# Frequency stage of an FFT token mixer: stacked f16 filter products, spectra turned through DRAM, inverse in 32x64 tiles two units late

## What was changed

In `mix_frequencies`:

- The three f16 products of `h` become two. The rows are stacked to 3 x 35 = 105: the filter spectra are loaded in three copies (`STACK`), so that one product of 105 rows adds high*high, low*high and high*low. `v_mov` and `m_sta` are one tensor each; row factors (`c_rows`) choose high or low part per row block.
- Both forms of H come from TensorE: a product now has 128 moving columns ([-im], [re], [im] in `fwd`, two windows of them) and a pair of products with matrices in columns [M, 0] and [0, M] gives [re, im] and [-im, re] at once. There are 16 chunks of 4 channels with 8 products each, and one copy per chunk.
- `t1` and `t2` go. `mix` is copied to `y_sb`, SP stores it to `y_scratch` in DRAM (1 MB, 512-byte runs), waits for the store, and loads it back as `yt` with frequencies on partitions (2 transfers of 64 partitions, 8 KB runs).
- `inv` is done two units late (`LAG_INV`), all 4 chunks together, by 16 products of 32 rows x 64 weight columns x 512 columns at tile positions (32n, 64c), each accumulating two of them. It needs no zeros.
- `w` is kept in quads of images, so runs are 1 KB: 8 transfers of 128 KB per unit instead of 4 of 256 KB.

Outside: `prepare` stores the filter spectra three times (L274 before) and waits for all three; `z_scratch` gets a row pitch of 2176 floats in place of 2083; `finish` loads `w` for two image pairs at a time (4 MB in place of 2 MB).

```diff
-ZCOLS = NIMG * CH + NK
+ZCOLS = NIMG * CH + STACK
+ZPITCH = 2176
...
-            sp.dma_start(d["z"][:, :, NIMG * CH:ZCOLS], filt_z[:]).then_inc(filt_stored, 16)
+            for copy_of in range(3):
+                at = NIMG * CH + NK * copy_of
+                sp.dma_start(d["z"][:, :, at:at + NK], filt_z[:]).then_inc(filt_stored, 16)
...
-            sp.wait_ge(filt_stored, 16)
+            sp.wait_ge(filt_stored, 48)
...
-PLAN = [("x", 4), ("t1", 4), ("h", 2), ("t2", 2), ("h", 2), ("t2", 2), ("h", 2), ("inv", 2), ("h", 2), ("inv", 2),
-        ("mix", 4)]
-TAIL = ("t1", "t2", "inv")
+PLAN = [("x", 4), ("h", 16), ("inv", 4), ("mix", 4)]
+TAIL = ("inv",)
+LAG_INV = 2
...
             def body(u, slot, use):
...
+                if not known(u, NUNIT - 2, NUNIT - 1):
+                    sp.wait_ge(chunk_ready, chunks_until(u, pos["x", 3]))
+                    after_wait(sp, sp_turn)
+                    load(u + 2, slot)
+                for e in range(2):
+                    sp.wait_ge(saved[e], chunks_until(u, pos["mix", 3], e))
+                after_wait(sp, sp_turn)
+                store_y(slot)
+                if not known(u, 0, 1):
+                    load_inv(u, slot)
+                sp.wait_ge(y_stored[slot], 16 * use)
+                after_wait(sp, sp_turn)
+                load_y(slot)
...
-                        for i in range(8):
-                            for n, (m, v) in enumerate(((0, 0), (0, 1), (1, 0))):
-                                mm = nc.tensor.matmul(bank[:, NF * i:NF * i + NF], m_sta[m][:, 8 * k + i, :],
-                                                      v_mov[v][:], start=(n == 0), stop=(n == 2))
+                        for i in range(4):
+                            e = 4 * k + i
+                            for n in range(2):
+                                mm = nc.tensor.matmul(
+                                    bank[:, 2 * NF * i:2 * NF * i + 2 * NF],
+                                    m_sta[:, 2 * e + 1 - n:2 * e + 3 - n, :].rearrange("k b d -> k (b d)"),
+                                    v_mov[:, NF * (1 - n):NF * (3 - n)], start=(n == 0), stop=(n == 1))
...
-                        mm = nc.tensor.matmul(bank, inv[1 - slot][:, s, :], yt[:, 8 * g:8 * g + 8, s, :],
-                                              start=True, stop=True)
+                        for at in range(4):
+                            bank_free(pe, u, pos["inv", at])
+                        pe.wait_ge(y_loaded[slot], 32 * (use - 1))
+                        pe.wait_ge(inv_loaded[slot], 16 * (use - 1))
+                        for c in range(2):
+                            for r in range(2):
+                                for n in range(4):
+                                    rows = slice(32 * n, 32 * n + 32)
+                                    mm = nc.tensor.matmul(
+                                        ring[64 * c:64 * c + 64, pos["inv", n] % RING, :], inv[slot][rows, r, :],
+                                        yt[slot][rows, 8 * c:8 * c + 8, r, :], start=(r == 0), stop=(r == 1),
+                                        tile_position=(32 * n, 64 * c))
...
-                        copy(hf[:, :, 0, e8], src)
-                        copy(hf[0:CH, :, 1, e8], src[CH:2 * CH], -1.0)
-                        copy(hf[CH:2 * CH, :, 1, e8], src[0:CH]).then_inc(saved[which], 1)
+                        copy(hf[:, :, :, 4 * k:4 * k + 4], bank.rearrange("p (e r f) -> p f r e", r=2, f=NF)
+                             ).then_inc(saved[which], 1)
...
-                for copy_of in range(2):
-                    dst, src = m_part(0, copy_of, c)
-                    nc.scalar.activation(dst, src, ACT.Copy, scale=sc[KI * copy_of:KI * copy_of + NK, M_SCALE:M_SCALE + 1]
-                                         ).then_inc(m_saved[0], 1)
+                dst, src = m_part(c)
+                nc.scalar.activation(dst, src, ACT.Copy, scale=row_scale[0:STACK, 3:4]).then_inc(m_high, 1)
...
-                sp.dma_start(w_in[slot][:], w_pairs[q]).then_inc(w_loaded[slot], 16)
+            def load_w(g, slot):
+                sp.dma_start(w_in[slot][:].rearrange("r a n -> r (a n)"), w_quads[g]).then_inc(w_loaded[slot], 16)
```

More of the change, by code:

```diff
@@ L122, in constants @@
     fwd = fwd.reshape(NUNIT, 128, 128)
-    ib = np.zeros((NUNIT, 2, 2, NALPHA, 2, 2, 2, NA))
-    for h in range(2):
-        ib[:, h, :, :, :, h] = inv.transpose(0, 2, 4, 1, 3, 5)
-    inv = ib.reshape(NUNIT, 128, 2 * 128)
+    fwd = np.concatenate([-fwd[:, :, NF:], fwd], 2)
+    inv = inv.transpose(0, 1, 4, 2, 3, 5).reshape(NUNIT, 2 * NALPHA, 128)
+    inv = np.concatenate([inv, inv], 1)
+    rows = np.zeros((128, 4))
+    rows[NK:2 * NK, 0], rows[0:STACK, 1] = 1.0, 1.0
+    rows[NK:2 * NK, 1] = -1.0
+    rows[2 * NK:STACK, 2], rows[0:2 * NK, 3] = 1.0, 1.0
+    rows[2 * NK:STACK, 3] = -1.0
     center = np.kron(np.eye(2), np.eye(CH) - 1.0 / CH)
@@ L799, in chunk_is_there @@
 def chunk_is_there(stage, u):
-    return (u > 0) if stage in TAIL else (u < NUNIT)
+    return (u >= LAG_INV) if stage in TAIL else (u < NUNIT)
 def chunks_until(u, p, engine=None):
@@ L811, in chunks_until @@
     per_unit = sum(1 for _, _, at in plan if engine in (None, at % 2))
-    missing = sum(1 for stage, _, at in plan if stage in TAIL and engine in (None, at % 2))
+    missing = LAG_INV * sum(1 for stage, _, at in plan if stage in TAIL and engine in (None, at % 2))
     return per_unit * u - missing + sum(1 for _, _, at in plan if at <= p and engine in (None, at % 2))
@@ L977, in unit @@
                         continue
-                    bank_free(pe, u, p)
+                    if stage != "inv":
+                        bank_free(pe, u, p)
                     bank = ring[:, p % RING, :]
@@ L1030, in body @@
+                    if stage != "inv":
+                        mm.then_inc(chunk_ready, 1)
             def body(u, slot, use):
-                unit(u, slot, use, True, not is_first(u))
+                unit(u, slot, use, True, not known(u, 0, 1))
             for c in range(M_CHUNKS):
                 if c >= RING:
-                    for e in range(2):
-                        pe.wait_ge(m_saved[e], 2 * (c - RING + 1))
+                    pe.wait_ge(m_saved, c - RING + 1)
                 half, at = divmod(512 * c, M_COLS // 2)
@@ L1081, in unit @@
                     if (stage, k) == ("inv", first_inv):
-                        eng.wait_ge(w_free, u)
+                        eng.wait_ge(w_free, u - 1)
+                    if (stage, k) == ("mix", first_mix) and not known(u, 0, 1):
+                        eng.wait_ge(y_stored[slot], 16 * (use - 1))
                     if stage == "x":
@@ L1181, in sem @@
             return own.enter_context(nc.semaphore(name))
-        w_in = [sb(f"w_in{i}", [NROW, NA * 128]) for i in range(2)]
+        w_in = [sb(f"w_in{i}", [NROW, NA, 256]) for i in range(2)]
         x1_in = [sb(f"x1_in{i}", [NB, NA * 128]) for i in range(2)]
```

291 lines of the change are left out of this document (134 added, 157 removed).

## The computation

```
t = tokens(x)                       # [32, 3136, 64]
Vf   = rfft(phi, n=4096)            # 16 filters
Uf_p = rfft(u, n=4096); Uf_m = rfft(u * (-1)**t, n=4096)
out  = einsum('btkd,k,kde->bte', irfft(Vf * Uf_p), sigma**.25, M_plus)
     + einsum('btkd,k,kde->bte', irfft(Vf * Uf_m) * (-1)**t, sigma**.25, M_minus)
     + sum_i shift(u, i) @ M_u[i]   # 3 taps
t = t + sum over 4 branches (first T, T/2, T/4, T/8 tokens) of weight_i * out_i
```

## Baseline

| | |
|---|---|
| time, median of 3 runs | 1750.33 us (1748.39 to 1750.87) |
| profiled execution, first to last instruction (its span) | 1736.6 us |
| TensorE busy | 1432.2 us, 82% of the span |
| VectorE busy | 1307.7 us, 75% |
| ScalarE busy | 991.2 us, 57% |
| GpSimd busy | 594.8 us, 34% |
| moved by transfers | 248.80 MB, mean 143 GB/s |
| `mix_frequencies`, first to last product | 799.66 to 1503.2 us |

### One profiled run, no edit

How to read it: one execution, slowest core, us unless ns; L and a number is a source line. 1 busy time by engine, 2 the same in 40 slices (tenths; PEclk the granted TensorE clock), 3 DMA queues, 4 the chain that set the end, 5 groups by cost and what they waited for, 6 DMA issues and landing times. The chain is left out here.

```text
span 1736.6 us, 41546 instructions
## 1 busy us (share of the span) xinstructions
PE 1432.2 (82%) x16001; PEld 985.5 (57%) x16001; DVE 1307.7 (75%) x1818; ACT 991.2 (57%) x1781; POOL 594.8 (34%) x539
## 2 busy tenths in 40 slices
PE   2668888888888888554799999999999999596877
PEld 1334444444444444214688888888888888453444
DVE  4588888888888888867778888888888888453334
ACT  1455656666666666275667766666666767332223
POOL 1247777777777777300011111111110111100000
PEclk9889999999999999677999999999999999898889
DMA  8125555666566665550643434434443444399997
GB/s 150 26 75 123 123 122 132 141 140 142 131 129 132 131 131 94 92 107 18 195 126 107 107 107 108 108 107 110 109 110 106 116 110 109 103 371 365 364 380 276
DMA packets 107388, 248.80 MB, mean 143 GB/s; under 512 B 11205, under 2 KB 85287, under 8 KB 93799
## 3 DMA queue, kind: packets, MB, share of 16 engines
q1 hardware_dynamic: 94806, 189.04, 41.5%
q0 software_dynamic: 12544, 59.25, 12.3%
HBM read 129.20 MB, written 119.06 MB: 143 GB/s over the span
## 5 line engine op out<-in xcount | busy, mean ns | idle before, releaser
L931 POOL DMA_DIRECT2D w_scratch<-wf x128 | 87.5, 691 | 670.9 <-DVE wf L1136 647.2
L1117 ACT ACTIVATE hf<-ring 64x512 f32<-64x512 f32 (+1 forms) x384 | 227.6, 593 | 48.9 <-PE ring L991 41.9
L991 PEld LDWEIGHTS ring<-v_mov,m_sta 99*128 99x128 f16 x6144 | 196.6, 98 | 22.0 <-issue 19.0
L546 PE MATMUL p_conv<-signs_padded,conv_w 128*128 128x448 bf16 x1008 | 198.2, 354 | 11.6 <-ACT conv_y L612 11.6
L991 PE MATMUL ring<-v_mov,m_sta 99*128 99x64 f16 x6144 | 200.3, 193 | 2.7 <-DVE hf L1136 1.5
L650 POOL TENSOR_TENSOR conv_y<-conv_y,x_in 128x448 f32<-128x448 f32 x112 | 180.0, 1622 | 40.4 <-ACT conv_y L612 32.5
L1136 DVE COPY hf<-ring 128x512 f32<-128x512 f32 (+1 forms) x256 | 175.1, 684 | 5.5 <-PE ring L991 0.7
L518 PE MATMUL p_rt<-ident,conv_y 128*98 128x128 f32 x512 | 91.9, 319 | 100.5 <-DVE x_t L731 54.1
L546 PEld LDWEIGHTS p_conv<-signs_padded,conv_w 128*128 128x128 bf16 x1008 | 96.6, 97 | 115.5 <-issue 18.8
L1259 PE MATMUL p_out<-w_in,last_masked 128*98 128x512 f32 x256 | 145.6, 654 | 18.7 <-DMA w_in<-w_scratch 18.7
L518 PEld LDWEIGHTS p_rt<-ident,conv_y 128*98 128x98 f32 x512 | 71.1, 173 | 156.3 <-DVE x_t L731 68.9
(11 more groups left out here) (151 smaller groups left out, 2911.5 us busy)
## 6 DMA issues: line engine op xcount, KB each, us to landing
z_in<-z_scratch SPq DMA_DIRECT2D x32, 1041.5 KB, 7.4
z_scratch<-z_sb SPq DMA_DIRECT2D x16, 2048.0 KB, 17.1
w_scratch<-wf POOLq DMA_DIRECT2D x128, 256.0 KB, 4.9
w_in<-w_scratch SPq DMA_DIRECT2D x16, 2048.0 KB, 11.5
x_in<-in_x SPq DMA_DIRECT2D x16, 1568.0 KB, 10.9
x_scratch<-x_t SPq DMA_DIRECT2D x16, 1568.0 KB
out_dram<-out_sb POOLq DMA_DIRECT2D x16, 1568.0 KB, 13.5
x_in<-x_scratch SPq DMA_DIRECT2D x12, 1568.0 KB
```

What stands on the lines that cost most here:

```text
L546: mm = nc.tensor.matmul(p_conv[:, c % 2, 0:CW], keep["conv_w"][:, t, :], pad[:, rows, t % 3:t % 3 + WID], start=(t == 0), stop=(t == 8))
L931: nc.gpsimd.dma_start(w_units[u, h, s], wf[64 * h:64 * h + 64, s].rearrange("p (q i) e -> p q (i e)", i=2)).then_inc(w_stored, 16)
L991: mm = nc.tensor.matmul(bank[:, NF * i:NF * i + NF], m_sta[m][:, 8 * k + i, :], v_mov[v][:], start=(n == 0), stop=(n == 2))
L1117: return nc.scalar.activation(dst, src, ACT.Copy, scale=scale)
```

## Expected

TensorE was taken to bound the frequency stage, transfers the last stage. 1736.6 - 86 - 26 + 27 - 2 + 15 + 8 = 1672.6 us of span, plus 13.7 to the timed median: 1686; own range 1660 to 1710, with rivals 1640 to 1745.

## Measured

Faster: a run takes 6.2% less time than it did.

The changed kernel took 1639.28 us (median of 4 runs, 1635.14 to 1645.81), the kernel before, beside it, 1750.6. The ratio on record, which compares fast runs alone, is 0.938, its 95% interval 0.933 to 0.943. I had said 1686 us and a range from 1640 to 1745. The direction was right.

A forecast was written before the change was run, and what follows sets the result against it.

The forecast's parts named there:

- The unit: One unit of the frequency stage: TensorE's period falls from 21.31 to 19.1 us, 2.2 less, with no stall for copies.
- rival D: In h, the weight load sets the pace, 10.2 to 12.5 us instead of 7.6: 1769 us at least; chance 0.05.
- the one for inv: In the unit, 16 products take 3.65 us, as four row tiles side by side, the pace taken from mix.
- rival A: In inv, column halves overlap as well as row groups, eight tiles at once, 1.8 to 2.7 us: 1640 us; chance 0.14.
- Rival C: In inv, row tiles don't overlap well: two at a time give 1796 us, none 2008; chance 0.09.
- The loop: All units of the frequency stage, to the last mix: 693.4 us before, 608 after, -86.
- Filter weights: Ahead of unit 0: VectorE's 16 steps of 2.7 us become eight, so unit 0 starts earlier, -26 us.
- Filter spectra: At the start, ahead of the norm block: three stores for one, two more at 13.5 us each, uncovered, +27 us.
- z pitch: Aligned rows of z may quicken the z stores and shrink ScalarE's last wait for one: 0 to -4, taken as -2 us.
- Out of the loop: From the last mix to the last stage: y store, y load, inv, copies and w stores lengthen the chain, +15 us.
- Last stage: Bound by transfers with the same bytes; first product waits for 4 MB, x1 queues behind: 0 to +18, taken as +8 us.
- rival B: In the frequency stage, transfers become the bound at 20.7 us a unit: 1737 us; chance 0.14.

## Afterwards

### Why the prediction was right, and where its terms were off

*The unit.* Right in its order (TensorE bounds it, no stall for copies), and in x, mix, `p_v` and h (7.24 for 7.6; rival D fell). The term that failed is the one for inv, where I let mix stand for it and took 3.65 "for four row tiles". The two column halves were on the list only as rival A. All eight tiles run at once: 1.93 us, and 3.60 when they are made four. That is 1.7 of the 2.3 us by which the unit came out shorter. My ground against A, that the second half is queued behind the first, was a belief of mine that no row carried. It is not empty, though: with one row group the second half did start 5.6 us late. With four row groups, the second half's first record starts within 0.08 us of the block's first. Rival C, one row group after another, fell.

*The loop.* 30 units at 2.3 us less would be 70 us below my 608. It came to 49, because the two stalls took nearly 20 back. The step that missed them is the sum of a unit's transfers: it was taken for a steady unit (I took 17 us, it was 14.6), and asked nothing of the 6.4 MB that are loaded once in the loop. Before, they met a share of 0.40; in the new loop they had 2 us a unit. With three of the four loads ahead of the loop unit 3 lost 3.0 us. Why TensorE loses 5.9 us around unit 17 stays open.

*Filter weights.* -26 predicted, -18 measured. I halved VectorE's steps and called the rest covered, but halving them uncovered TensorE: 3.93 us a step for the two selection products at the lower clock. At full clock they take 2.06, less than VectorE's 2.7, and that is how the profile before had them. In the kernel before again the clock fell there too, 2 us in, and the stage took no longer for it (54.6 us against 54.4), since VectorE had two steps of 2.7 us there for each pair of products. This is the question I had asked everywhere else, what is late next. The runs agree: 36.4 us in ten of the eleven profiles of the changed kernel and its variants, 35.3 in the one in which the first product still had the full clock.

*Filter spectra.* +27 predicted, +21.7 measured, by the right mechanism. The price of 12.3 to 14.2 us a store was read at the old pitch; with the new one they land faster. Without the padding the start is 67.9 us, 27.7 more than before.

*z pitch.* -2 predicted, -6.8 measured in the norm block. I credited it only at ScalarE's last wait. It works in the start too. By the means above it is worth 4 to 5 us in the norm block, and the rest of the 6.8 is scatter.

*Out of the loop.* +15 predicted, +18.5 measured, in the chain as given: y store, y load, inv (13.97 us of waiting), w store, w_in. The nearness of the two is in part luck. Up to w_in the chain grew by 12.4 us, and 6.1 are the 4 MB instead of 2, which I had (as 5.6) in the term of the last stage. With w in pairs the whole way out is 4 to 5 us shorter again.

*Last stage.* +8 predicted (5.6 of it for the first 4 MB, which these marks count to the way out), +26.7 read from the two profiles, but some 12 by the means of fourteen. The profile before had caught the shortest last stage of six. The same slip sits in my last step: I added the 13.7 us by which the runs' median stood over that profile to the forecast too. It was for the most part that profile's good luck in the last stage (10.8 us below the mean of the six), not a constant, and not what lies around the first and last instruction: the changed kernel's profiled run took 1645.81 us with a span of 1643.9, and its median is 4.6 us below that span.

*Transfers as the bound (rival B)* did not come, but stood nearer than a share of 0.87 looks: 1 MB more made them the bound.

*The number.* That the time meets rival A's 1640 us is half luck. A's mechanism is what happened, and it alone would take 1686 to about 1634. The rest of the unit (-18), the stalls (+20), the start, norm block and out (-7), the filter weights (+8), the last stage (+19) and the 13.7 us of the last step (-18) are errors that nearly cancel.

### What to carry to other kernels

Count tiles in both directions: products of a quarter of the rows and half of the columns shared the array eight at a time here, with all eight tiles standing next to each other in the queue. When a stage gets shorter, add up what is transferred once in it, not only per turn, and move that to where the transfers are idle; spreading it within the stage gained nothing here, where a unit had 2 us of slack. Price a scattered store by its runs, and look at the pitch of its rows. And profile the kernel before twice ahead of reading a difference of stages that transfers bound.

### What the runs showed of the hardware that I had not expected

- Sixteen f32 products of 32 rows, 64 output partitions and 512 columns take 1.93 us in eight tiles, 3.60 in four, and 19.5 where all share one row group (at a falling clock, some 12 without the fall by the estimate above): there the second column half starts only when two products of the first are left.
- Stores of 512-byte runs land in 8.9 us for 2 MB at a row pitch of 8704 bytes, and in 17.4 at 8612.
- The granted clock fell to 1.2 GHz, and stayed there for 30 us, with TensorE recorded busy throughout (761 to 791 us in the filter weights; again in the run with one row tile). In the kernel before the same products ran at full clock for over 14 us in one profile, and for 2 us in the other.
- One program's last stage took 216.3 and 239.5 us in two executions.
